# Entangling with real and imaginary part on alternate partitions and turns done as matrix products

## The diff under test

The states are kept in a layout with channel and part (real, imaginary) on neighbouring partitions, queries and keys side by side on the free axis. Each gate's half angle is turned away first, so that in the turned frame the gate multiplies the real part and the imaginary part each by 1 + ctrl * gain, with gain = cos - 1 + sin or cos - 1 - sin. TensorE turns each head with a 128x128 matrix `spin` (a mask times cosines and sines, made by GpSimd and, for the first round, VectorE) and sums the squares of both parts with a mask (`level`); ScalarE makes the squares and the factor; VectorE multiplies the two (`new_state`). A last product with `swap` gives the keys' crossed parts. The DMAs of halves go, and so do the 32 idle products ahead of the scores. The storing and reloading of the values stay as they were.

```diff
+        GATES = (slice(5, 7), slice(3, 5), slice(1, 3), slice(0, 1))
+        N_CHUNK = len(GATES)
+        STEPS = DEPTH * N_CHUNK
+        TURN_BANKS, LEVEL_BANKS = (0, 1, 2, 3), (4, 5, 6, 7)
+        SWAPPED_HEADS = (slice(5, 8), slice(3, 5), slice(1, 3), slice(0, 1))
...
-        WARM = (7, 32, 16, 14, 3, 2, 7, 0, 6, 12, 0, 25)
+        WARM = (7, 0, 16, 14, 3, 2, 7, 0, 6, 12, 0, 25)
+        def turns_of(g):
+            both = trig[:, A_COS:A_COS + 2 * N_SIN].rearrange("p (s k) -> p k s", s=2)
+            n = g.stop - g.start
+            return both[:, A_ROT + g.start:A_ROT + g.stop, :].unsqueeze(2).to_broadcast([P, n, P // 2, 2])
+        def by_part(t):
+            return t.rearrange("p g (m s) -> p g m s", s=2)
...
+            sp.dma_start(masks[:], a["masks"]).then_inc(d_masks, 16)
...
+            sp.dma_start(swap[:], a["swap"]).then_inc(d_swap, 16)
...
-            sp.wait_ge(s_z, 2 * 2 * (DEPTH - 1))
-            sp.wait_ge(s_k_halves, 2)
-            sp.wait_ge(s_k_neg, 2)
-            last = Z[DEPTH - 1]
-            for q in range(NT):
-                of_q, of_k = slice(2 * QD * q, 2 * QD * q + QD), slice(2 * QD * q + QD, 2 * QD * (q + 1))
-                sp.dma_start(Kt[of_q, :, :], last[of_k].rearrange("p a h n -> p a (h n)")).then_inc(s_qk_moved, 16)
...
+            pool.wait_ge(s_trig, 1)
+            pool.wait_ge(d_masks, 16)
+            for n in range(1, DEPTH):
+                g = slice(n * N_ROT, (n + 1) * N_ROT)
+                nc.gpsimd.tensor_tensor(by_part(spin[:, g.start - N_ROT:g.stop - N_ROT]),
+                                        by_part(masks[:, 2, :].unsqueeze(1).to_broadcast([P, N_ROT, P])), turns_of(g),
+                                        ALU.mult).then_inc(s_spin, 1)
...
-                    many = c.stop - c.start
-                    if n == 1:
-                        pool.wait_ge(s_z0, 2 * (k + 1))
-                        pool.wait_ge(s_last, 2)
-                    else:
-                        pool.wait_ge(s_z, 2 * (step - 1))
-                    by_head = m22[:, n * N_ROT + c.start:n * N_ROT + c.stop].unsqueeze(2).to_broadcast([P, many, P])
-                    nc.gpsimd.tensor_tensor(M[:, 1, c, :], Z[n - 1][:, 1, c.start + 1:c.stop + 1, :], by_head,
-                                            ALU.mult).then_inc(s_add_y, 1)
-                    pool.wait_ge(s_sq2, step + 1)
-                    nc.gpsimd.tensor_tensor(ctrl[:, c, :], sq2[:, 0, c, :], sq2[:, 1, c, :], ALU.add).then_inc(s_ctrl, 1)
-                    if POOL_ADDS[k]:
-                        pool.wait_ge(s_w, (n - 1) * N_ROT + many + k * (N_ROT - 4))
-                        pool.wait_ge(s_add_y, adds_y(step, k) - 1)
-                        nc.gpsimd.tensor_tensor(M[:, 1, c, :], M[:, 1, c, :], W[:, 0, c, :], ALU.add).then_inc(s_add_y, 1)
+            pool.wait_ge(s_top, 1)
+            nc.gpsimd.tensor_scalar(U3[:, 0:2, QH - 1, :], U[1][:, :, QH - 1, :], 1.0, None, ALU.mult).then_inc(s_top_last, 1)
...
+            def turned(step):
+                n, c = divmod(step, N_CHUNK)
+                g = GATES[c]
+                to = in_bank(TURN_BANKS[c], g)
+                if n == 0:
+                    pe.wait_ge(s_r, 1 if c < 2 else 2)
+                    pe.wait_ge(s_spin0, 1 if c < 2 else 2)
+                else:
+                    pe.wait_ge(s_state, step - N_CHUNK + 1)
+                    pe.wait_ge(s_top, 1)
+                    pe.wait_ge(s_spin, n)
+                for i in range(g.start, g.stop):
+                    if n == 0:
+                        for k in range(2):
+                            mm = nc.tensor.matmul(to[:, i - g.start, k, :], spin0[:, i, k], raw[:, i + 1, :],
+                                                  start=True, stop=True)
+                    else:
+                        src = U[n] if i + 1 < QH - 1 else U[1]
+                        mm = nc.tensor.matmul(to[:, i - g.start], spin[:, (n - 1) * N_ROT + i], src[:, 0:2, i + 1, :],
+                                              start=True, stop=True)
+                mm.then_inc(s_turned, 1)
+            def level(step):
+                n, c = divmod(step, N_CHUNK)
+                g = GATES[c]
+                to = in_bank(LEVEL_BANKS[c], g)
+                if n == 0:
+                    pe.wait_ge(d_masks, 16)
+                    pe.wait_ge(s_ctrl0, 1 if c == 0 else 2)
+                    if c == 0:
+                        pe.wait_ge(s_vb, 1)
+                    for k in range(2):
+                        mm = nc.tensor.matmul(to[:, :, k, :], masks[:, k, :], sq0[:, g, :], start=True, stop=True)
+                else:
+                    pe.wait_ge(s_square, step - N_CHUNK + 1)
+                    pe.wait_ge(s_factor, step - N_CHUNK + 1)
+                    mm = nc.tensor.matmul(to, masks[:, 2, :], square[:, g], start=True, stop=True)
+                mm.then_inc(s_level, 1)
+            def swapped(c):
+                pe.wait_ge(s_state, STEPS - N_CHUNK + c + 1)
+                pe.wait_ge(s_factor, STEPS - N_CHUNK + c + 1)
+                if c == 0:
+                    pe.wait_ge(d_swap, 16)
+                    pe.wait_ge(s_top_last, 1)
+                nc.tensor.matmul(swapped_bank(c), swap[:], U3[:, 1, SWAPPED_HEADS[c], :], start=True,
+                                 stop=True).then_inc(s_swapped_ps, 1)
+            turned(0)
+            for step in range(1, STEPS):
+                turned(step)
+                level(step - 1)
+            swapped(0)
+            level(STEPS - 1)
+            for c in range(1, N_CHUNK):
+                swapped(c)
...
-            pe.wait_ge(s_z, 4 * (DEPTH - 1) - 2)
-            warm(WARM[1], 7)
-            pe.wait_ge(s_qk_moved, (2 * NT - POOL_MOVES) * 16)
-            pe.wait_ge(s_q_moved_pool, POOL_MOVES * 16)
-            pe.wait_ge(s_r, 2)
+            pe.wait_ge(s_swapped, N_CHUNK - 1)
+            pe.wait_ge(s_swapped_dve, 1)
...
-            act.wait_ge(s_coef, 1)
-            cos_phase = trig[:, A_COS + A_PHASE:A_COS + A_PHASE + 1]
-            sin_phase = trig[:, A_PHASE:A_PHASE + 1]
...
-                    step = 2 * (n - 1) + k
-                    if n == 1:
-                        act.wait_ge(s_z0, 2 * (k + 1))
-                        act.wait_ge(s_last, 2)
-                    else:
-                        act.wait_ge(s_z, 2 * (k + 1))
-                        act.wait_ge(s_top, 2 * (DEPTH - 1))
-                    if step >= 2:
-                        act.wait_ge(s_ctrl, step - 1)
-                    nc.scalar.activation(sq2[:, :, c, :], Z[n - 1][:, :, c, :], ACT.Square).then_inc(s_sq2, 1)
-                    if step >= 2:
...
-                    for i in range(c.start, c.stop):
-                        gate = n * N_ROT + i
-                        ins = nc.scalar.activation(W[:, :, i, :], Z[n - 1][:, :, i + 1, :], ACT.Copy,
-                                                   scale=m12[:, gate:gate + 1])
-                        ins.then_inc(s_w, 1)
...
-            qh, kh = Qt[:].rearrange("p (h n) -> p h n", n=P), Kt[:].rearrange("p a (h n) -> p a h n", n=P)
-            for k, c in enumerate((slice(4, QH), slice(0, 4))):
-                act.wait_ge(s_z, 4 * (DEPTH - 2) + 2 * (k + 1))
-                nc.scalar.activation(kh[:, 1, c, :], last[:, 0, c, :], ACT.Copy, scale=-1.0).then_inc(s_k_neg, 1)
-                if k == 0:
-                    nc.scalar.activation(kh[:, 0, c, :], last[:, 1, c, :], ACT.Copy).then_inc(s_k_halves, 1)
-                    nc.scalar.activation(qh[:, c, :], last[:, 0, c, :], ACT.Copy).then_inc(s_q_halves, 1)
-            act.wait_ge(s_q_halves, 2)
-            for q in range(NT - POOL_MOVES):
-                of_q, of_k = slice(2 * QD * q, 2 * QD * q + QD), slice(2 * QD * q + QD, 2 * QD * (q + 1))
...
+            def squared(step):
+                n, c = divmod(step, N_CHUNK)
+                g = GATES[c]
+                act.wait_ge(s_state, step - N_CHUNK + 1)
+                nc.scalar.activation(square[:, g].rearrange("p g a n -> p a g n"), U[n][:, 0:2, g, :],
+                                     ACT.Square).then_inc(s_square, 1)
+            def factors(step):
+                n, c = divmod(step, N_CHUNK)
+                g = GATES[c]
+                act.wait_ge(s_level, step + 1)
+                act.wait_ge(s_coef, 1)
+                if n:
+                    act.wait_ge(s_state, step - N_CHUNK + 1)
+                for i in range(g.start, g.stop):
+                    gate = n * N_ROT + i
+                    ins = nc.scalar.activation(factor[:, i], in_bank(LEVEL_BANKS[c], g)[:, i - g.start], ACT.Identity,
+                                               scale=gain[:, gate:gate + 1], bias=1.0)
+                ins.then_inc(s_factor, 1)
+            def swapped_copy(c):
+                act.wait_ge(s_swapped_ps, c + 1)
+                nc.scalar.activation(U3[:, 2, SWAPPED_HEADS[c], :], swapped_bank(c), ACT.Copy).then_inc(s_swapped, 1)
+            act.wait_ge(s_turned, 1)
```

(139 more changed lines are left out.)

82 lines of the change are left out of this document (15 added, 67 removed).

## The program it belongs to

```python
def _entangle(state, gates):              # state: complex [B, S, heads=8, 16]
    for depth in range(3):
        g = gates[depth, :7]
        theta, phi = g[:, 0][None, None, :, None], g[:, 1][None, None, :, None]
        s1, s2 = state[:, :, :-1], state[:, :, 1:]
        ctrl = jnp.abs(s1) ** 2
        rot = cos(theta / 2) * s2 + sin(theta / 2) * jnp.exp(1j * phi) * jnp.conj(s2)
        new = ctrl * rot + (1.0 - ctrl) * s2
        state = jnp.concatenate([new, state[:, :, -1:]], axis=2)
    return state
...
qq, kq, vq = [_quantum_encode(t, photonic_phases) for t in (q, k, v)]   # t / |t| * exp(i phase)
q_ent, k_ent = _entangle(qq, gates), _entangle(kq, gates)
pattern = einsum('bsid,bsjd->bsij', conj(q_ent), k_ent)      # heads against heads, per token
# |pattern|^2 -> softmax for 4 circuits -> sqrt -> weighted sum of vq -> projection, layer norm
```

## Baseline

| | us |
|---|---|
| time, median of 2 runs | 192.16 (191.66 to 192.66) |
| the profiled execution's own time | 192.04 |
| its span (slowest of 8 cores: 184.8 to 190.1) | 190.1 |
| busy: TensorE, VectorE, ScalarE, GpSimd | 128.4, 105.2, 89.6, 52.7 |
| first half of the queries and keys normalised (L1079) | 16.51 to about 17.2 |
| scores start (L523) | 55.31 |
| weighted sums, first half, start (L536) | 72.56 |
| weighted sums, second half, start (L536) | 80.98 |

### Its profile

How to read it: one execution, slowest core, us unless ns; L and a number is a source line. 1 busy time by engine, 2 the same in 40 slices (tenths; PEclk the granted TensorE clock), 3 DMA queues, 4 the chain that set the end, 5 groups by cost and what they waited for, 6 DMA issues and landing times.

```text
span 190.1 us, 3465 instructions; the slowest of 8 cores (184.8 to 190.1 us)
## 1 busy us (share of the span) xinstructions
PE 128.4 (68%) x1103; PEld 79.8 (42%) x1112; DVE 105.2 (55%) x223; ACT 89.6 (47%) x172; POOL 52.7 (28%) x80
## 2 busy tenths in 40 slices
PE   6471000007969298898689707999986888999990
PEld 1350000003349135365367303343432467899980
DVE  1657999999700689874426724568721226222233
ACT  0295954234004684651253413877883137544333
POOL 4004586580769720740050110221110100000000
PEclk9978555555897969999979965799999699999999
DMA  4700000000691699900003161000000000000000
GB/s 122 201 0 0 2 2 0 0 0 3 136 86 18 117 291 298 398 14 0 0 0 97 48 174 75 16 2 2 3 0 0 3 0 0 0 3 0 2 2 28
DMA packets 12314, 10.19 MB, mean 54 GB/s; under 512 B 8785, under 2 KB 10841, under 8 KB 11721
## 3 DMA queue, kind: packets, MB, share of 16 engines
q1 hardware_dynamic: 12025, 9.59, 19.3%
q10 hardware_dynamic: 176, 0.19, 0.4%
q0 software_dynamic: 96, 0.20, 0.3%
HBM read 8.20 MB, written 0.98 MB: 48 GB/s over the span
## 4 chain that ended last, share of the span: by engine, by line
PE 40%; DVE 17%; ACT 14%; issue 11%; DMA 11%; SPq 2%; POOL 2%; DVEq 1%; ACTq 1%; POOLq 0%
PE ps L773 7%; PE ps L754 6%; PE ps L626 5%; PE ps L638 5%; DMA Qs<-q_scratch 4%; PE ps L601 4%; DMA Kt<-states 3%; DMA early_sb<-early 2%; PE ps L486 2%; DMA k_scratch<-Kt 2%; PE ps L523 2%; ACT probs L898 2%; DVE M L1106 2%; POOL M L396 2%; PE ps L504 1%
## 5 line engine op out<-in xcount | busy, mean ns | idle before, releaser
L486 PE MATMUL ps<-idle 128*128 128x512 bf16 x118 | 33.9, 445 | 35.4 <-DVE states L1122 28.7
L486 PEld LDWEIGHTS ps<-idle 128*128 128x128 bf16 x124 | 13.3, 111 | 53.8 <-issue 45.2
L1300 DVE TENSOR_REDUCE neg_max<-ps 128x2 f32<-128x1024 f32 x16 | 19.2, 1222 | 10.9 <-PE ps L601 10.9
L979 ACT ACTIVATE probs<-ps 128x512 f32<-128x512 f32 x32 | 18.4, 596 | 11.3 <-PE ps L626 10.6
L999 ACT ACTIVATE Z<-ps,late_sb 128x256 f32<-128x256 f32 x32 | 13.1, 474 | 10.4 <-PE ps L754 10.3
L773 PE MATMUL ps<-w_sb,Z 128*128 128x128 f32 x128 | 15.6, 276 | 0.5 <-ACT Z L999 0.5
L773 PEld LDWEIGHTS ps<-w_sb,Z 128*128 128x128 f32 x128 | 15.2, 192 | 1.2 <-issue 0.9
L754 PE MATMUL ps<-M,w_sb 128*128 128x256 f32 x64 | 15.1, 381 | 0.0
L601 PE MATMUL ps<-states,Qs 128*128 128x512 bf16 x29 | 10.2, 435 | 6.5 <-DMA Qs<-q_scratch 5.7
L1394 DVE SCALAR_TENSOR_TENSOR sq<-ps,weight,sq 128x128 f32<-128x128 f32 x16 | 5.5, 351 | 15.6 <-PE ps L773 15.5
L626 PE MATMUL ps<-Qs,states 128*128 128x256 bf16 x64 | 13.0, 300 | 0.6 <-ACT Qs L968 0.2
(11 more groups left out here) (218 smaller groups left out, 240.2 us busy)
## 6 DMA issues: line engine op xcount, KB each, us to landing
w_sb<-w SPq DMA_DIRECT2D x4, 1024.0 KB, 11.9
Z<-row_of SPq DMA_DIRECT2D x1, 864.0 KB, 12.6
states<-k_scratch SPq DMA_DIRECT2D x3, 288.0 KB
Kt<-states SPq DMA_DIRECT2D x4, 128.0 KB, 4.6
Qs<-q_scratch SPq DMA_DIRECT2D x3, 144.0 KB
k_scratch<-Kt SPq DMA_DIRECT2D x3, 128.0 KB
xT_sb<-xT SPq DMA_DIRECT2D x1, 256.0 KB, 4.3
x<-x_rows SPq DMA_DIRECT2D x1, 256.0 KB, 5.0
```

Of the source, the lines that this page charges most:

```text
L486: nc.tensor.matmul(ps[:, bank, :], idle[:, 0:P], idle[:], start=True, stop=True)
L979: nc.scalar.activation(probs[:, g % 2, k, j:j + 2, :].rearrange("p j t -> p (j t)"), ps[:, TILE_BANKS[k % 2], :], ACT.Exp).then_inc(s_prob ...
L1300: nc.vector.tensor_reduce(neg_max[:, p % 2, j * NQ:(j + 1) * NQ], ps[:, 2 * (u % 2):2 * (u % 2) + 2, :], AX, ALU.max, negate=True).then_in ...
```

## On the chip

New time over old: 0.9487, so faster.

| | before | after |
|---|---|---|
| time, median of all runs | 191.26 us (188.45 to 200.62, 10 runs) | 180.15 us (179.07 to 182.06, 11 runs) |
| ratio to before | 1 | 0.9487 (95%: 0.9437 to 0.9538) |
| the profiled execution's own time / span | 192.04 / 190.1 | 179.32 / 177.8 |

The change makes the kernel 5.1% faster, 9.8 us by the ratio and 11.1 us by the medians.

What follows compares the result with a forecast made beforehand. VectorE was taken to pace the old entangling, TensorE the new, with the values' store and reload bounding the way to the weighted sums; 192.2 minus 6 minus 1 gave about 185.5 us, range 181.5 to 190.5.

Steps and rivals of the forecast that it cites:

- 6 us of shorter entangling: Entangling, up to the last state: it would end at about 41 us instead of 46.84, 6 us sooner.
- 1 us of everything else: Outside the entangling: 0.7 us after the last state and perhaps 0.5 in the second half, against 0.3 of angle work.
- the forecast had 0.7: From last state to weighted sums: 25 us instead of 25.7, giving 0.7 us more.
- TensorE would set the pace at about 6.6 us a round: Entangling: 14 products of 256 columns per depth on TensorE, 0.47 us each, so 6.6 us a depth and 20 for three.
- the last state would end near 41 us: End of entangling: start at 17.3 us plus 20 of TensorE work, a 1.5 tail and some 2 of waits.
- 3.5 us of tail and waits: Entangling, added to TensorE's 20 us: a tail of 1.5 us and some 2 us of waits.
- The clock would still be at full when TensorE starts, and stay mostly high: Entangling: TensorE starts at 17.3 us with the clock at 1.00 and, having little idle time, mostly keeps it high.
- The feared fall to half for the whole stage: Entangling: half clock makes TensorE's 20 us 40, last state near 58, kernel about 202 us; chance of slower 0.09.
- The 7 us of earlier scores: Scores: start 1.6 us after the last state instead of 8.5; not credited, because the value path isn't shortened.
- The value path itself isn't shortened: 16.4 us for store and reload: After the last state: sign work ends 3.5 us after it, then 16.4 for store and reload, 5 for idle matmuls.
- 0.3 us of extra angle work at the start: Ahead of the first projection's bias: added angle work costs 0.3 us.
- Perhaps 0.5 us in the second half: Second half of the kernel: a further gain of perhaps 0.5 us.

## Looking back

### Why the prediction had the way right and the size too small

The forecast was 185.5 us from 192.16, 3.5% less, by 6 us of shorter entangling and 1 us of everything else. Measured were 5.1% and 180.15 us, below its range. By the means over the cores the last state came 4.9 us sooner, and the way from there to the weighted sums was 4.6 us shorter where the forecast had 0.7. The main cause of the extra gain is that the eight DMAs of halves, which the change removes, had also been slowing the store of the values: from its issue to that of the reload it took 7.66 us beside them and 5.13 without, which is 2.5 of the 3.9 us that the forecast missed on this way. With the transfers taken out of the kernel before, together with 22 idle products ahead of the scores, the store took 5.15 us and the kernel 185.99; with the new entangling alone, the transfers kept and the scores waiting for them, the kernel took 184.17; with both changes 180.15.

- **TensorE would set the pace at about 6.6 us a round, and the last state would end near 41 us.** Right in the sum, in part by luck. Counted from TensorE's first turn to VectorE's last product of each round, the three rounds took 11.1, 6.1 and 5.9 us (17.75, 28.84, 34.92 and 40.77 us). The forecast had three of 6.6 and 3.5 us of tail and waits; the slow first round used up that allowance. The last state ended at 40.77 us on the slowest core, 6.1 sooner. On the mean of the cores it is 4.9 sooner.
- **The clock would still be at full when TensorE starts, and stay mostly high.** The first part failed. TensorE stood for 3.41 us before its first turn, and the granted clock was then 0.50 for 3.6 us and 0.86 for the next 7.1; the turning products came 0.21 us apart at the lower level and 0.11 at the full one. From 28.4 us it was 1.00. The feared fall to half for the whole stage didn't come.
- **The 7 us of earlier scores are not to be credited in full, because the values' store and reload end last.** Right in kind. The sums start 17.3 us after the scores when their other input, the amplitudes that are made from the scores (`ampT`), ends last: so in the kernel before, where the idle products were done 0.8 us earlier on the mean, and in the changed one with the transfers put back and waited for (17.4). In the changed kernel they start 20.0 us after the scores, on all eight cores with the idle products behind the reload up against them. Signing the values in the third round, with a memset of GpSimd kept out of VectorE's way, let them start 2.3 us sooner.
- **The value path itself isn't shortened: 16.4 us for store and reload.** This step failed; it is the term of the sum that was mis-sized. Store and reload took 12.4 us on the slowest core (43.99 to 56.40), and 12.3 on the mean against 15.6 before; the other 0.8 of the 16.4 is that I had read one core, the slowest. The store's part fell from 7.66 to 5.13 us, the reload's from 7.90 to 7.21. The issue after the last state fell from 3.67 to 3.22, and the wait behind the reload, which before held 0.8 us of waiting for the amplitudes, from 6.58 to 5.66. I had read the store's duration as its own, when the eight transfers of halves were in flight beside it.
- **The same step, seen from both sides.** Taken out of the kernel before, with GpSimd's later memset held back, the transfers shortened the way from last state to sums from 25.8 to 20.6 us: the store landed 2.51 us faster and was issued 0.89 sooner, 0.74 came from the reload, and 1.07 behind it, 0.8 of it the wait for the amplitudes. The 0.89 is SyncE's queue, which issues in order: on the slowest core of the kernel before, the sign work ends at 49.53 us, and the store is issued at 50.50, behind the last of four transfers.

```profile
47.64 2.75 SPq L296 DMA_DIRECT2D Kt<-states  x4
...
48.84 0.69 DVE L1135 TENSOR_TENSOR vb<-vb,v_sum 128x512 uint32<-128x512 uint32 x1
```

- Put back into the changed kernel with nothing waiting for them, the transfers made the store land 1.57 us later. The way from last state to sums grew from 21.2 to 24.0 us, but 1.36 of that is another thing: GpSimd, held until the last state to issue three of the transfers, made a product beside VectorE's small mask of the values' signs, which took 1.57 us instead of 0.20. So this run shows the slower landing, and its total overstates the transfers.
- The store was the slower the longer it shared the DMA engines with the transfers. From its issue it took about 5 us to land with none, 6.1 and 6.6 in the two runs with the transfers put back (they were in flight for about 3.1 and 3.5 us of it), and 7.5 in the kernel before (4.5 us). The Trainium skill, page "DMA: Bandwidth & Descriptors", section "Queues, rings and completion order", says that each DMA engine takes turns among the queues that have work for it, packet by packet; the store's slower landing beside transfers of three queues agrees. No run here separates that sharing from the store's place behind SyncE's own four transfers, or from other contention at the destination.
- The reload's 0.7 us has no shown cause. The transfers had landed about 3 us before it was issued. Over eight traces it took 7.1 to 7.2 us where the scores were over or nearly over when it began, and 7.8 to 8.5 us where they ran beside it (means).
- **0.3 us of extra angle work at the start.** Too small. The first half of the normalised tile was ready at 17.95 us instead of 15.89 (means). Only between the two slowest cores, which I had looked at, is it 0.3 (17.2 and 17.5), since the one of before started late. By the timeline of the changed kernel two things are new there: VectorE's first `spin` products (1.29 us), and GpSimd's (4.55 us), beside which VectorE's first coefficient takes 1.37 us where it took 0.17. No run took them away:

```profile
9.54 4.55 POOL L387 TENSOR_TENSOR sq<-masks_sb,trig 128x896 f32<-128x896 f32 x2 [6.59 <-ACT trig L851]
...
12.76 1.37 DVE L1106 TENSOR_SCALAR cos_m<-trig 128x21 f32<-128x21 f32 x1
...
14.41 1.29 DVE L1113 TENSOR_TENSOR F<-masks_sb,trig 128x512 f32<-128x512 f32 x2
```

- From the normalised tile to the last state the stage fell from 29.7 to 22.7 us on the mean. So the entangling gained 7.0 us and lost 2.1 at its start.
- **Perhaps 0.5 us in the second half.** Right: from sums to layer norm 19.83 became 19.34. A further 1.3 us come later, between the first store of keys in layer two and the end (89.6 and 88.3, means). I have no cause for it. In the variants of the changed kernel the same stretch took 88.3 to 89.3 us, so it need not belong to the change.
- The two parts don't add up: 7 us for the entangling and 5.2 for the transfers against 9.8 for both. Amplitudes and values run side by side, and whichever ends last hides a part of what the other gained.

### What to carry to other kernels

A transfer's duration in a trace holds whatever else was in flight and ahead of it in its issuer's queue; when a change removes transfers, reprice those beside them from a stretch without that traffic, and not from the same row. Before crediting or refusing a gain, follow every path that joins behind it, and look for a fixed distance (here 17.3 us from scores to sums) that tells which one ends last. And when a wait is taken away, look at what it had been holding back: here a memset of GpSimd ran into VectorE's critical work in two of six runs, and hid half of one gain and all of another. A wait that is added does the same: with the transfers put back, GpSimd came late to a product, and that product cost the store's issue 1.36 us.

### What the runs showed of the hardware

- VectorE's small `TENSOR_SCALAR` on data in SBUF stands still while GpSimd works: 0.19 us alone, 3.09 and 3.33 us beside a memset of 3.51 us, 1.57 us beside a product of 1.31 us, each time ending within 0.1 us of GpSimd's work. It appears as busy time, not as a wait. `TENSOR_TENSOR` of two SBUF inputs was slowed by GpSimd's products in the kernel before. Here the first product on 384 columns starts under GpSimd's L392 (38.32 to 39.64 us) and ends 0.4 us behind it. The second, of the same shape, comes next and takes 0.55 us, and GpSimd's product that starts with it takes 1.67 us where the same one took 1.35 at 29.08 us:

```profile
38.44 1.61 DVE L1116 TENSOR_TENSOR M<-M,ctrl 128x384 f32<-128x384 f32 x1
39.97 1.67 POOL L396 TENSOR_TENSOR M<-M,W 128x512 f32<-128x512 f32 x1 [0.34 <-ACT W L849]
39.98 0.55 DVE L1119 TENSOR_TENSOR M<-M,ctrl 128x384 f32<-128x384 f32 x1
```

  The new product with one input in PSUM took 0.69 us for 512 columns with a memset beside it and without. The Trainium skill, page "SBUF — State Buffer", section "Who interferes with whom", says that the two engines share one port pair as an exclusive lock, taken by a `tensor_scalar` in a fast mode and, against GpSimd's reads, by a `tensor_tensor` with both inputs in SBUF; these rows agree. So a part of the 25.90 us for which VectorE showed as busy in the old entangling was waiting, and taking one input of its products from PSUM may be worth more than the count of instructions says; no run measured that part alone.
- With the values signed in the third round and the memset held back, TensorE had 3.19 us without work ahead of the weighted sums on the slowest core. The sums' first half then took 2.82 us at a granted clock of 0.77 and the 25 idle products behind it 6.60 at 0.84; without the gap, in the changed kernel, 1.97 and 5.57 at 1.00. In the changed kernel and three variants of it the way from the sums to the layer norm was the longer the lower this clock (means): 19.34 us at 1.00, 20.00 at 0.95, 20.30 at 0.92, 20.49 at 0.87. An early input can hand TensorE a gap, and the gap is paid in the next stretch.
